# Attention loop: the two tile loads of a step on VectorE, at the step's head or behind its product and its scores

## What was changed

`tiles_of`, which loaded both numbers at the head of the step, becomes `tile_of`, which loads one. The first load now stands behind the step's product, the second behind its scores. Nothing else changes: no instruction is added to the loop or taken from it on the other engines, and the sums, their order and their waits are the same.

```diff
--- before.py
+++ after.py
@@ -2468,9 +2468,9 @@
                             v.tensor_scalar(fac[:, :], colS[0:H, 0:1], M[0:H, 0:1], 0.0, ALU.subtract, ALU.min).then_inc(args, 1)
                             v.tensor_tensor(A[:, :], psM[:, 0:P], M[:, :], ALU.subtract).then_inc(args, 1)
 
-                        def tiles_of(b, k):
+                        def tile_of(b, k, x):
                             q = RING * b + k - LAG - 1
-                            return [dve.value_load(tile_u[0:1, bass.ds(QU * q + 2 * x, 1)], min_val=0, max_val=NT - 1) for x in range(2)]
+                            return dve.value_load(tile_u[0:1, bass.ds(QU * q + 2 * x, 1)], min_val=0, max_val=NT - 1)
 
                         def regroup(b, k, t):
 
@@ -2508,30 +2508,32 @@
                             j, past = k % HP, began(b, k - HP) and (new or k < HP)
                             summing = began(b, k - LAG - 1)
                             weighing = began(b, k - LAG) and (new or k < LAG)
-                            if summing:
-                                t = tiles_of(b, k)
                             if past and j == 1:
                                 maxima(b, k)
                             if new:
                                 products(b, k)
+                            if summing:
+                                t0 = tile_of(b, k, 0)
                             if past and j == 0:
                                 unit_ends(b, k)
                             if summing and (k - LAG - 1) % HP == 0:
-                                regroup(b, k, t[0])
+                                regroup(b, k, t0)
                             if new:
                                 scores(b, k)
+                            if summing:
+                                t1 = tile_of(b, k, 1)
                             if past and j == 0:
                                 across(b, k, ["rows"])
                             if summing:
-                                add(b, k, 0, t[0])
+                                add(b, k, 0, t0)
                             if past and j == 0:
                                 across(b, k, ["scans"])
                                 if summing:
-                                    add(b, k, 1, t[1])
+                                    add(b, k, 1, t1)
                             if weighing:
                                 weigh(b, k)
                             if summing and not (past and j == 0):
-                                add(b, k, 1, t[1])
+                                add(b, k, 1, t1)
 
                         def body(b):
                             c.at(b, PER)
```

## What the kernel has to compute

```python
def _L1_gnn_ref(h, src, dst, W_qkv, b_qkv, W_out, b_out):
    ...
    qkv = (h @ W_qkv + b_qkv).reshape(n, 3, H, DH)
    q, k, v = (qkv[:, 0], qkv[:, 1], qkv[:, 2])
    score = jnp.einsum('ehd,ehd->eh', q[dst], k[src]) * SCALE
    mx = jax.ops.segment_max(score, dst, num_segments=n)
    ex = jnp.exp(score - mx[dst])
    denom = jax.ops.segment_sum(ex, dst, num_segments=n)
    attn = ex / denom[dst]
    msg = attn[:, :, None] * v[src]
    h_new = jax.ops.segment_sum(msg, dst, num_segments=n)
    ...
```

## Baseline

| what | value |
|---|---|
| time, median of 3 runs | 2754.92 us (2754.56 to 2764.13) |
| the profiled execution's own time | 2762.02 us |
| its span, first to last instruction | 2760.2 us |
| mean granted TensorE clock | 0.846 of full speed |
| busy share of the span | PE 77%, DVE 65%, POOL 54%, ACT 41% |
| attention: first product to last product | 1607.7 to 2265.6 us |

### One profiled run, no edit

The page is one execution under the profiler, slowest core; times in us unless marked ns, Lnnn a source line. Parts: engine busy times, 40 slices in busy tenths (PEclk is TensorE's granted clock), DMA queues, the critical chain, the costliest instruction groups (busy, mean ns, idle before and its releaser), DMA issues. The chain is left out here.

```text
span 2760.2 us, 50135 instructions
## 1 busy us (share of the span) xinstructions
PE 2133.0 (77%) x10310; PEld 1630.3 (59%) x10311; DVE 1800.1 (65%) x4940; ACT 1123.9 (41%) x2764; POOL 1496.9 (54%) x1275
## 2 busy tenths in 40 slices
PE   4888778778773679999986857777777776589990
PEld 3666556556552466777773535555555554479990
DVE  7678766777776543333727558888888886654436
ACT  2355444444440232222332056766666661113332
POOL 0788888888876006777120067777677750025540
PEclk7788778787875779999996979999999997579995
DMA  8878777777776503222217266666666653532225
GB/s 293 161 134 139 129 134 121 121 129 135 126 112 92 188 1 77 70 58 56 87 42 228 105 216 199 204 200 204 194 197 204 203 158 124 184 103 72 69 67 191
DMA packets 257055, 381.41 MB, mean 138 GB/s; under 512 B 35478, under 2 KB 185413, under 8 KB 256709
## 3 DMA queue, kind: packets, MB, share of 16 engines
q0 software_dynamic: 109808, 194.70, 34.3%
q1 hardware_dynamic: 128021, 155.22, 18.5%
q10 hardware_dynamic: 19136, 30.41, 3.1%
HBM read 264.28 MB, written 115.94 MB: 138 GB/s over the span
## 5 line engine op out<-in xcount | busy, mean ns | idle before, releaser
L1050 POOL DMA_INDIRECT sum_tab<-Vs,spot x416 | 660.5, 1588 | 221.3 <-issue 104.5
L2388 POOL DMA_INDIRECT KV<-kv_tab,iS x448 | 467.1, 1043 | 189.3 <-issue 105.3
L898 PE MATMUL psV<-XN,Bs 128*128 x832 | 328.0, 511 | 144.6 <-issue 133.5
L898 PEld LDWEIGHTS psV<-XN,Bs 128*128 128x128 f32 x832 | 163.4, 237 | 279.4 <-issue 272.3
L2576 PE MATMUL psO<-msg,hot 128*128 128x264 f32 x896 | 233.5, 405 | 74.7 <-DVE agg L2496 53.7
L2564 PE MATMUL psQ<-Qs,hotT 128*128 x904 | 243.9, 418 | 56.4 <-issue 37.6
L2576 PEld LDWEIGHTS psO<-msg,hot 128*128 128x128 f32 x896 | 169.4, 198 | 127.1 <-issue 101.2
L2564 PEld LDWEIGHTS psQ<-Qs,hotT 128*128 128x128 f32 x904 | 174.2, 204 | 108.4 <-issue 81.7
L997 ACT COPY Vs<-psV 128x512 f32<-128x512 f32 x208 | 120.7, 586 | 261.1 <-DMA sum_tab<-Vs,spot 187.5
L1357 POOL DMA_INDIRECT ST<-h_tab,src x192 | 182.1, 949 | 58.5 <-issue 58.5
L2426 DVE TENSOR_TENSOR KV<-KV,psQ 128x1024 f32<-128x1024 f32 x112 | 136.7, 1220 | 77.2 <-issue 35.7
(11 more groups left out here) (590 smaller groups left out, 4401.3 us busy)
## 6 DMA issues: line engine op xcount, KB each, us to landing
kb<-key_rows SPq DMA_DIRECT2D x104, 256.0 KB
lowB<-low_tab SPq DMA_DIRECT2D x30, 512.0 KB, 4.2
sum_tab<-zeros ACTq DMA_DIRECT2D x4, 3328.0 KB, 15.6
parts<-sum_tab SPq DMA_DIRECT2D x20, 640.0 KB, 9.5
ye_tab<-Ye SPq DMA_DIRECT2D x20, 640.0 KB, 3.4
Y<-ye_tab SPq DMA_DIRECT2D x20, 640.0 KB, 8.5
lowB<-sort_tab SPq DMA_DIRECT2D x23, 384.0 KB, 5.4
keyB<-sort_tab SPq DMA_DIRECT2D x22, 384.0 KB, 5.7
```

The source lines that it names most:

```text
L898: ins = nc.tensor.matmul(psV[:, r % 2, x, :], Bs[:, q % 2, 2 * h + x, :], XN[:, bass.ds(t, 1), :].rearrange("p a d -> p (a d)"), start=Tru ...
L1050: pool.indirect_dma_start(out=sum_tabs[k], out_offset=bass.IndirectOffsetOnAxis(ap=spot[:, s, u:u + 1], axis=0), in_=Vs[:, j % VR, :], in_ ...
L2388: pool.indirect_dma_start(out=KV[:, s, u, :], out_offset=None, in_=kv_tab, in_offset=bass.IndirectOffsetOnAxis(ap=iS[:, s, u:u + 1], axis= ...
```

## Expected

VectorE, fullest at 85%, idles ahead of the product; 3.2 + 0.8 - 0.1 - 0.3 - 0.7 gains 2.9 us a pass, to 44.0. Lower clock (0.97) and gathers make it 45.5; 13 passes gain 30 us: 2725 us, range 2713 to 2743.

## Timing with the edit

Run time went down by 0.91%.

The changed kernel takes 2726.96 us, median of 5 runs (2725.26 to 2737.61), against 2754.56 for the kernel before beside it: a ratio of 0.9909 with a 95% interval of 0.9890 to 0.9928, faster by 0.7 to 1.1%. The forecast was 2725. On a second chip the same pair gave 0.9886 (0.9867 to 0.9906), with a median of 2720.85 us. The profiled execution took 2725.61 us, its span is 2723.8.

What follows compares the result with a forecast made beforehand.

Steps and rivals of the forecast that it cites:

- Part 1: VectorE's issue gaps ahead of the product in steps 0, 3, 4 and 7 close: 3.2 us a pass gained.
- Part 2: Products of steps 2 and 6 start 0.15 us behind their queries: 0.4 us gained each, 0.8 a pass.
- Part 3: First load, behind the product, hides beside its 1.22 us: nothing in plain steps, perhaps 0.1 us in steps 2 and 6.
- Part 4: Second load, behind scores, delays the first sum by 0.15 us in steps 1, 3, 5 and 7: 0.6 a pass.
- Part 5: TensorE is late next at steps 0, 4, 3 and 7: together 0.7 us a pass given back.
- the gathers: POOL's gathers and their pauses bind next: POOL alone allows 44.7 us a pass; step 4 has 1.0 us to spare.
- POOL's idle time down towards 140: Sign that the forecast is right: POOL's idle time falls from 174.3 us in 600 towards 140.
- The lower clock: Stretches at 1.2 GHz in steps 2 and 6 cost the mean pass 0.97 us, left unchanged.
- B: Rival: POOL's pauses shrink with the steps, a pass of 44.7 to 45.0 us, 2715 to 2719 us; chance 0.17.
- C: Rival: second load exposed or gathers bind harder, as at step 4; 2738 to 2742 us, at worst 1 us gained; chance 0.23.
- D: Rival: a load waits until VectorE is idle, behind product and scores in each step; slower, 2849 us; chance 0.04.
- E: Rival: another wait, the spread queries in all steps, replaces the gap; no gain, 2755 us; chance 0.04.

Runs made afterwards that it cites:

- the third load at the head: Kernel before, with a third load, its number unused, added at the step's head: 2816.26 us, ratio 1.0243 to the kernel before.
- a quarter of the table: Changed kernel, loading only the first quarter of each group's table of node numbers in the loop: 2719.76 us, ratio 0.9869 to the kernel before.
- the earlier copy: Changed kernel, with POOL copying the next group's indices ahead of the last step's gathers: 2717.31 us, ratio 0.9858 to the kernel before.

## Review

### Why the prediction was right

*Part 1, the four gaps: right.* 35.7 us of issue became 0.6, and the third load at the head gave 0.61 us back at the pass's head, near the 0.7 that a load takes of the sequencer.

*Part 2, steps 2 and 6: right, in about half of the passes.* The forecast let the product start 0.15 us behind the end of its queries. At step 2 the queries end at 2107.94 + 2.00 = 2109.94 and the product starts at 2110.09:

```profile
2107.94 2.00 PE L2566 MATMUL psQ<-Qs,hotT 128*128 x8 [0.46 <-issue]
```

```profile
2110.09 1.22 DVE L2426 TENSOR_TENSOR KV<-KV,psQ 128x1024 f32<-128x1024 f32 x1 [0.16 <-PE psQ L2566]
```

In all 24 such steps of the twelve passes it is 0.14 to 0.16. But the kernel before already had 0.14 to 0.16 in the 11 of 24 whose queries took over 2.5 us, at the lower clock, and 0.52 to 0.58 only in the others. So the 0.8 us a pass was there for passes at full clock, and the sum took it for every pass.

*Part 3, the first load: right.* Nothing between product and scores in the plain step (1.36 us).

*Part 4, the second load: mechanism right, size at the edge.* I took 0.15 us in four steps; it is 0.16 at step 3, and the rows of step 1 show 2108.03 - 2106.88 = 1.15, that is 0.01. Over the twelve passes the means are 0.02, 0.18, 0.02 and 0.03 in steps 1, 3, 5 and 7, 0.25 for 0.6.

```profile
2106.88 1.22 DVE L2432 TENSOR_REDUCE S<-KV 128x32 f32<-128x1024 f32 x1
2108.03 0.43 DVE L2496 TENSOR_TENSOR agg<-agg,psO 128x264 f32 x1
```

*Part 5 and the gathers: the right total by a partly wrong split.* I had VectorE with TensorE at 44.0 us, the lower clock at 0.97 on top, POOL at 44.7 and half a microsecond for their meeting. The first two together fit: where gathers are hardly waited for (a quarter of the table) the pass is 44.80, for 45.0; no run measures the 44.0 by itself. But with the lower clock gone it is still 45.39, so there the gathers hold it by themselves: POOL's pace was mis-sized by some 0.7. Of this, 32 x (1.063 - 1.048) = 0.5 us is longer gathers, 32 in a pass, which I had taken as fixed and which depend on how many start inside a `weigh`. In return the meeting of the two limits costs next to nothing (45.14 and 45.53 in the changed kernel's two profiles). The two errors cancelled, and that the total came out to the tenth is luck. "POOL's idle time down towards 140" came out at 139.8, but in 570 us: in 600 it is 147.

*The lower clock.* I left its stretches as they were. Query matmuls of over 2.5 us ahead of steps 2 and 6 number 11 of 24 in the twelve passes of the kernel before, 8 and 9 in the two profiles of the changed kernel. The 0.49 us of idle time that I named beside one of them is no sign by itself: a query matmul of 2.00 us has the same 0.49 ahead of it.

*The rivals.* B (gathers follow, 2715 to 2719) did not come, since POOL had only 7 us of waiting left. C failed by the size of part 4; its other half, step 4 waiting for its gather, came in 9 of 12 passes, and the idle time ahead of that product has a mean of 0.47 us, not a microsecond. D is excluded by the result, and by loads that start inside product and scores. E is half true in kind: other waits took the gaps' place, but 28 us (15.7 + 12.3, in 570) for 61 (35.7 + 25.4, in 600), not the whole.

*The rule on the load's floor.* The Trainium skill ("DMA: Bandwidth & Descriptors", "Latency and other measured facts") gives a `tensor_load` a floor of about 600 ns. By the prediction's estimate from it the first sums would have come 0.45 us late. Rows show 0.307 us for the load and 0.01 to 0.16 of delay. For this load, of one number from on-chip memory, the measurement decides.

### What to carry to other kernels

A register load cost VectorE next to nothing where an instruction of 1.22 us ran beside it, and 0.5 to 0.6 of its 0.7 us where only a sum of 0.42 us did: look for idle time called issue, and put such loads behind the longest instruction, not behind a short one. Moving half of them may already do, because the gap closes as soon as the remaining sequencer work fits. Before crediting a gap in full, work out how much real waiting the other engines have left: POOL's 40 us in 600 allowed 3.1 us a pass, and 2.29 came. Do not take the length of another engine's instructions as fixed in that sum.

### What was not expected of the hardware

A gather on POOL that starts inside VectorE's `weigh` ends 0.8 us behind it, and so took 1.96 us in the row above where others take 0.95. The mean follows: 987 ns where VectorE alone sets the pace (46.72 us a pass), 1049 and 1061 in the changed kernel, 1084 with the earlier copy. The row for the first:

```profile
L2388 POOL DMA_INDIRECT KV<-kv_tab,iS x364 | 359.1, 987 | 151.5 <-issue 98.1 <-DVE KV L2426 20.2 <-POOL iS L2376 18.1
```

It is not POOL's idle time that sets it: with the third load at the head POOL idles 187.3 us in 530, more than in any other run, and its gathers take 1046 ns.

And a few matmuls of 0.27 to 0.48 us in TensorE's idle times lifted the granted clock of the whole stretch from 0.97 to 1.00: 9.8 us for the kernel before, against the 28 that the change brings (2754.56 to 2726.96), and nothing once the gathers bind.
